# Two gate scalars loaded from another queue, and new instruction orders, in a gated attention and ternary FFN block

### What does this kernel compute?

```python
def block(x, ctx, g_xattn, g_ffn, w_gate, w_up, w_down, ln_weight):
    # x, ctx: (4, 256, 256) f32; w_gate, w_up: (1024, 256); w_down: (256, 1024)
    # fp8 attention product: x by rows of 128, ctx by 128x128 blocks
    def xattn(x, w):
        xq = quant_dequant_act_1x128(x)         # amax, scale to 448, e4m3fn, back
        wq = quant_dequant_weight_128x128(w)
        return jnp.einsum('emk,enk->emn', xq, wq)

    def bit_linear(x, w):                       # int8 rows, ternary weights
        s = 127 / jnp.clip(jnp.max(jnp.abs(x), -1, keepdims=True), 1e-5, None)
        sw = 1.0 / jnp.clip(jnp.mean(jnp.abs(w)), 1e-5, None)
        return jnp.einsum('bsh,oh->bso', jnp.round(x * s) / s,
                          jnp.clip(jnp.round(w * sw), -1, 1) / sw)

    def ffn(x):
        h = jax.nn.silu(bit_linear(x, w_gate)) * bit_linear(x, w_up)
        return bit_linear(rms_norm(h, ln_weight), w_down)

    x = x + jnp.tanh(g_xattn[0]) * xattn(layernorm(x), ctx)
    return x + jnp.tanh(g_ffn[0]) * ffn(layernorm(x))
```

### What was edited?

The two 4-byte gate loads leave the sync queue, where they stood between the first context half and x(2), and are issued by ScalarE behind its table load. The lists of GpSimd, ScalarE, VectorE and TensorE are reordered. Four steps change engines: centre_x(0) and centre_x1(1) go from ScalarE to GpSimd, centre_x1(0) from GpSimd to ScalarE, and move_q3(7) from ScalarE to VectorE, for which VectorE gets a function of its own. The diff below is cut: left out are reorderings of the part from about 30 us on, in which neighbouring steps change places by a few positions on all four engines.

```diff
--- before.py
+++ after.py
@@ -325,14 +325,9 @@
             def load_down():
                 sp.dma_start(w_sb[DOWN][:, :].rearrange("p (n f) -> p n f", n=K), wd_v).then_inc(d_w[DOWN], 16)
 
-            def load_gates():
-                sp.dma_start(gates_row[:, 0:1], g_xattn.unsqueeze(0)).then_inc(d_gates, 16)
-                sp.dma_start(gates_row[:, 1:2], g_ffn.unsqueeze(0)).then_inc(d_gates, 16)
-
             load_x_tile(0)
             load_x(1)
             load_ctx(0)
-            load_gates()
             load_x(2)
             load_x(3)
             load_ctx(1)
             ...
+            centre_x(0)
             root_1(0)
+            x_gains(0)
             scale_x(0)
-            x_gains(0)
             scale_ctx(0)
-            ctx_gain(0)
             centre_x(7)
             root_1(1)
-            weight_unit(GATE)
+            ctx_gain(0)
             attn_gain(0)
             scale_x(1)
             scale_ctx(1)
             attn_gain(1)
-            centre_x1(0)
+            weight_unit(GATE)
+            weight_unit(UP)
             ctx_gain(1)
             x_gains(1)
-            weight_unit(UP)
+            weight_unit(DOWN)
             attn_gain(2)
-            weight_unit(DOWN)
+            attn_gain(3)
+            centre_x1(1)
             root_2(0)
-            attn_gain(3)
             round_weights(DOWN)
             row_scales(0)
             root_2(1)
             ternary(DOWN)
+            quant_2(1)
             row_scales(1)
-            quant_2(1)
             add_x(6)
             root_2(2)
             add_x(7)
             ...
@@ -573,6 +569,8 @@
         def _(act):
             act.dma_start(x_sb[:, 1, :], x_v[:, 0, 1]).then_inc(d_x_second, 16)
             act.preload_act_table(ACT.Silu)
+            act.dma_start(gates_row[:, 0:1], g_xattn.unsqueeze(0)).then_inc(d_gates, 16)
+            act.dma_start(gates_row[:, 1:2], g_ffn.unsqueeze(0)).then_inc(d_gates, 16)
 
             def gates_tanh():
                 act.wait_ge(s_gates, 1)
             ...
-            centre_x(0)
             centre_x(1)
             centre_x(2)
             ctx_diagonal(0)
             halve_x(0)
+            gates_tanh()
             centre_x(4)
-            gates_tanh()
             centre_x(5)
+            centre_x(6)
             abs_sum(GATE)
             move_x(0)
-            centre_x(6)
+            ctx_diagonal(1)
             abs_sum(UP)
-            ctx_diagonal(1)
             move_ctx(0)
-            abs_sum(DOWN)
             round_weights(UP)
             move_weights(0)
+            abs_sum(DOWN)
             halve_ctx(1)
             halve_x(1)
-            centre_x1(1)
             move_weights(2)
+            centre_x1(0)
             move_weights(3)
             move_ctx(1)
             quant_2(0)
             ...
             move_q3(5)
             move_q3(6)
-            move_q3(7)
 
         @block.vector
         def _(dve):
@@ -979,6 +975,13 @@
                 dve.tensor_scalar(q3[:, t % 2, :], hw[:, t % HW_BUFS, :], inv3[:, t, 0:1], MAGIC, ALU.mult,
                                   ALU.add).then_inc(s_q3[t], 1)
 
+            def move_q3(t):
+                dve.wait_ge(s_q3p, t + 1)
+                if t >= 2:
+                    dve.wait_ge(s_dmm, t - 1)
+                dve.tensor_copy(q3T[:, t % 2].rearrange("p c m -> p (c m)").bitcast(F32),
+                                spare[t % 2]).then_inc(s_q3T[t], 1)
+
             def residual(t):
                 dve.wait_ge(s_dmm, t + 1)
                 dve.wait_ge(s_dgain, t + 1)
@@ -1000,53 +1003,53 @@
             ctx_amax(0)
             ...
+            ctx_column_max(0)
             x_aggr(4)
-            ctx_column_max(0)
             small_x(0)
-            x_aggr(5)
             x_stats(6)
             ctx_clip(0)
-            x_aggr(6)
+            x_aggr(5)
             ctx_invert(0)
             low_x(0)
+            x_stats(7)
+            x_aggr(6)
             ctx_amax(1)
-            x_stats(7)
             halve_ctx(0)
             small_ctx(0)
+            x_aggr(7)
             low_ctx(0)
+            ctx_column_max(1)
+            x_amaxes(1)
             weight_scale(GATE)
-            x_aggr(7)
             weight_invert(GATE)
-            ctx_column_max(1)
+            x_max(1)
             round_weights(GATE)
-            x_amaxes(1)
-            ternary(GATE)
             weight_scale(UP)
-            x_max(1)
             weight_invert(UP)
             x_invert(1)
+            ternary(GATE)
+            add_attn(0)
             ctx_clip(1)
-            add_attn(0)
+            x1_stats(0)
             ctx_invert(1)
+            ternary(UP)
             add_attn(1)
-            x1_stats(0)
+            x1_aggr(0)
             move_weights(1)
-            x1_aggr(0)
-            weight_scale(DOWN)
-            ternary(UP)
             x1_stats(1)
             small_ctx(1)
+            weight_scale(DOWN)
+            x1_aggr(1)
             weight_invert(DOWN)
-            x1_aggr(1)
             low_ctx(1)
             small_x(1)
             low_x(1)
+            add_attn(2)
             row_amax2(0)
-            add_attn(2)
+            x1_stats(2)
             row_max2(0)
-            x1_stats(2)
+            x1_aggr(2)
             row_invert2(0)
-            x1_aggr(2)
             add_attn(3)
             ...
@@ -1114,6 +1117,7 @@
             quant_3(7)
             residual(4)
             residual(5)
+            move_q3(7)
             residual(6)
             residual(7)
 
             ...
+            turn_ctx_max(1)
             weight_sum(GATE)
-            turn_ctx_max(1)
             turn_ctx(0)
             weight_sum(UP)
             spread_ctx_max(1)
             attn(0)
+            turn_weights(0)
             attn(1)
-            turn_weights(0)
+            attn(2)
             turn_weights(1)
+            turn_weights(2)
+            attn(3)
             weight_sum(DOWN)
-            attn(2)
-            attn(3)
-            turn_weights(2)
             turn_weights(3)
             turn_ctx(1)
             turn_x(1)
             ...
```

More of the change, by code:

```diff
@@ L543, in _ @@
             weigh_h(1)
+            centre_x1(7)
             root_2(3)
-            centre_x1(7)
             root_3(1)
             weigh_h(2)
+            root_3(2)
             weigh_h(3)
+            down_gains(0)
             row_scales(3)
-            down_gains(0)
-            root_3(2)
-            down_gains(1)
             root_3(3)
@@ L555, in _ @@
             root_3(4)
+            down_gains(1)
             weigh_h(5)
@@ L728, in _ @@
             centre_x1(4)
+            centre_x1(5)
             part_attn(7)
-            centre_x1(5)
             move_q2(1)
@@ L734, in _ @@
             quant_2(2)
+            move_weights(4)
+            gate(2)
             centre_x1(6)
-            gate(2)
-            move_weights(4)
             square_sum(1)
@@ L745, in _ @@
             move_down_sums()
+            gate(5)
             move_q3(0)
-            gate(5)
             square_sum(4)
@@ L752, in _ @@
             move_q3(1)
+            move_q3(2)
             gate(7)
+            scale_down(1)
             quant_3(3)
-            move_q3(2)
-            scale_down(1)
             square_sum(6)
+            scale_down(2)
             move_q3(3)
-            scale_down(2)
             quant_3(5)
@@ L1065, in _ @@
             row_amax2(2)
+            add_attn(7)
+            row_max2(2)
             x1_stats(6)
-            row_max2(2)
-            add_attn(7)
             row_invert2(2)
+            x1_stats(7)
             x1_aggr(6)
-            x1_stats(7)
             gated(1)
@@ L1074, in _ @@
             x1_aggr(7)
+            move_q2(2)
+            row_max3(0)
             gated(2)
-            row_max3(0)
-            move_q2(2)
             row_invert3(0)
@@ L1080, in _ @@
             row_amax2(3)
+            gated(3)
             row_max3(1)
             row_max2(3)
-            gated(3)
+            move_weights(5)
+            row_invert2(3)
+            h_amax(2)
             row_invert3(1)
-            row_invert2(3)
-            move_weights(5)
-            h_amax(2)
             gated(4)
-            h_amax(3)
             row_max3(2)
             move_q2(3)
+            h_amax(3)
             row_invert3(2)
+            row_max3(3)
             gated(5)
-            row_max3(3)
+            row_invert3(3)
             weigh_h(4)
-            row_invert3(3)
             residual(0)
@@ L1306, in _ @@
             up(0)
+            turn_q2(1)
             attn(7)
-            turn_q2(1)
             gate(1)
             up(1)
+            turn_weights(4)
             gate(2)
-            turn_weights(4)
+            turn_q2(2)
             up(2)
-            turn_q2(2)
+            turn_weights(5)
             gate(3)
@@ L1317, in _ @@
             gate(4)
-            turn_weights(5)
             turn_q3(0)
@@ L1324, in _ @@
             up(5)
+            gate(6)
             down(0)
```

(5 more changed lines are left out.)

### What does the profiler show before the change?

The page is one execution under the profiler, slowest core; times in us unless marked ns, Lnnn a source line. Parts: engine busy times, 40 slices in busy tenths (PEclk is TensorE's granted clock), DMA queues, the critical chain, the costliest instruction groups (busy, mean ns, idle before and its releaser), DMA issues.

```text
span 72.8 us, 1386 instructions
## 1 busy us (share of the span) xinstructions
PE 49.1 (67%) x400; PEld 33.7 (46%) x400; DVE 62.0 (85%) x155; ACT 55.3 (76%) x84; POOL 58.7 (81%) x89
## 2 busy tenths in 40 slices
PE   0000248999899555546883896939999996959940
PEld 0000028879786464422230542616564744848920
DVE  0197999889789998989999999899999998997440
ACT  3370075998899999694799999999999999973300
POOL 6816838739899998989999998999999989559900
DMA  0889999999200000000000000000000000000185
GB/s 9 285 253 292 336 365 364 347 401 414 104 0 5 9 0 0 5 0 0 0 0 0 5 0 0 0 0 9 0 0 0 0 0 5 0 0 9 62 334 180
DMA packets 5003, 6.90 MB, mean 95 GB/s; under 512 B 260, under 2 KB 3844, under 8 KB 4996
## 3 DMA queue, kind: packets, MB, share of 16 engines
q1 hardware_dynamic: 4852, 6.69, 27.0%
q10 hardware_dynamic: 144, 0.13, 0.5%
HBM read 5.77 MB, written 1.05 MB: 94 GB/s over the span
## 4 chain that ended last, share of the span: by engine, by line
POOL 29%; PE 17%; issue 15%; DVE 15%; DMA 12%; SPq 4%; ACT 4%; POOLq 0%; DVEq 0%
DMA wg_sb<-in_L_ffn_w_gate_dram 12%; POOL hw L479 5%; DVE amax L960 5%; DVE h L948 4%; PE ps_u L1227 4%; PE ps_d L1278 4%; POOL m L448 3%; ACT w_junk L608 3%; POOL c_v L398 3%; POOL x_v L389 3%; PE ps_x L1278 2%; PE ps_g L1227 2%; POOL x1c L452 2%; PE ps_spare L1256 2%; POOL w_tern L508 2%
## 5 line engine op out<-in xcount | busy, mean ns | idle before, releaser
L479 POOL TENSOR_TENSOR hw<-h,lnw 128x1024 f32<-128x1024 f32 x6 | 14.2, 2364 | 0.3 <-DVE m L966 0.2
L948 DVE SCALAR_TENSOR_TENSOR h<-ps_u,row_scale,silu 128x1024 f32<-128x1024 f32 x8 | 10.2, 1278 | 0.4 <-issue 0.4
L667 ACT ACTIVATE silu<-ps_g,row_scale 128x1024 f32<-128x1024 f32 x8 | 8.9, 1111 | 1.1 <-PE ps_g L1227 1.1
L1227 PE MATMUL ps_u<-wuT,q2T 128*128 128x512 f16 x32 | 8.2, 377 | 2.3 <-DVE h L948 2.1
L960 DVE TENSOR_REDUCE amax<-hw 128x1 f32<-128x1024 f32 x8 | 9.7, 1207 | 0.0
L1227 PE MATMUL ps_g<-wgT,q2T 128*128 128x512 f16 x32 | 8.2, 379 | 1.4 <-ACT silu L667 1.4
L675 ACT ACTIVATE h_sq<-h 128x1025 f16<-128x1025 f32 x8 | 8.5, 1066 | 0.1
L1134 PE MATMUL ps_x<-ident_f,c_pmax 128*32 128x128 f32 x4 | 1.2, 414 | 8.7 <-DVE c_pmax L836 8.7
L1278 PE MATMUL ps_d<-wdT,q3T 128*128 128x256 f16 x48 | 6.2, 272 | 1.0 <-DVE y L985 0.7
L691 ACT ACTIVATE q3T<-ps_spare 128x512 f32<-128x512 f32 x8 | 4.9, 608 | 2.4 <-PE ps_spare L1256 2.4
L774 DVE BATCH_NORM_STATS2 bn<-x_sb 128x6 f32<-128x256 f32 x8 | 3.1, 409 | 3.3 <-DMA x_sb<-in_x_dram 3.3
(11 more groups left out here) (129 smaller groups left out, 156.6 us busy)
## 6 DMA issues: line engine op xcount, KB each, us to landing
ctx_sb<-in_ctx_dram SPq DMA_DIRECT2D x2, 512.0 KB, 5.5
wg_sb<-in_L_ffn_w_gate_dram SPq DMA_DIRECT2D x1, 1024.0 KB, 8.4
wu_sb<-in_L_ffn_w_up_dram SPq DMA_DIRECT2D x1, 1024.0 KB, 10.9
wd_sb<-in_L_ffn_w_down_dram SPq DMA_DIRECT2D x1, 1024.0 KB, 11.7
x_sb<-in_x_dram SPq DMA_DIRECT2D x3, 256.0 KB, 4.6
out_dram<-y SPq DMA_DIRECT2D x3, 256.0 KB, 2.0
lnw<-in_L_ffn_ln_weight_dram SPq DMA_DIRECT2D x1, 512.0 KB, 9.8
out_dram<-y SPq DMA_DIRECT2D x2, 128.0 KB, 2.1
```

Source lines behind the costliest of these rows:

```text
L479: pool.tensor_tensor(hw[:, t % HW_BUFS, :], h[:, t % 3, 0:F], lnw[:, :], ALU.mult).then_inc(s_hw[t], 1)
L667: act.activation(silu[:, t % 2, :], ps_g[:, :], ACT.Silu, scale=row_scale[:, t, GATE:GATE + 1]).then_inc(s_silu, 1)
L948: dve.scalar_tensor_tensor(h[:, t % 3, 0:F], ps_u[:, :], row_scale[:, t, UP:UP + 1], silu[:, t % 2, :], ALU.mult, ALU.mult).then_inc(s_h, 1)
L1227: last = pe.matmul(ps[:, c * BANK:(c + 1) * BANK], q2T[:, (t // J) % 2, t % J, k, :], wT[:, k, c * BANK:(c + 1) * BANK], start=(k == 0), s ...
```

### What were the times without the change?

| what | value |
|---|---|
| time, median of 3 (lowest, highest) | 74.3 us (74.3, 74.58) |
| the profiled execution: its time, its span | 74.58 us, 72.8 us |
| busy, PE (TensorE matmul) | 49.1 us (67%) |
| busy, DVE (VectorE) | 62.0 us (85%) |
| busy, ACT (ScalarE) | 55.3 us (76%) |
| busy, POOL (GpSimd) | 58.7 us (81%) |
| chain that ended last, by share | POOL 29%, PE 17%, issue 15%, DVE 15%, DMA 12%, SPq 4%, ACT 4% |
| DMA engines busy, tenths, first 12 of 40 slices | 088999999920 |
| VectorE busy, tenths, first 20 of 40 slices | 01979998897899989899 |

### What was expected?

The prediction took a chain passing between all engines as the bound, VectorE busiest (62.0 of 72.8 us). Terms: 0.3 + 0.7 - 0.2 - 0.4 = 0.4 us off, so 73.9 us, range 73.0 to 75.1.

### What happened to the run time?

Faster: a run takes 0.56% less time than it did.

The changed kernel takes 74.19 us (median of 22 runs, 73.92 to 74.82) against 74.72 us for the kernel before (22 runs, 74.21 to 75.71). The ratio is 0.9944, 95% interval 0.992 to 0.9967: faster by 0.56%, or about 0.42 us. The ratio is taken over the faster executions alone, while the two medians, which lie 0.53 us apart, are of all 22. The profiled execution of the changed kernel took 74.16 us with a span of 72.4 us.

What follows compares the result with a forecast made beforehand.

Steps and rivals of the forecast that it cites:

- The sync queue issues x(2) and the weights 0.72 us earlier, and the weights land 0.3 us earlier.: Kernel start: without gate loads and two short gaps, sync issues 0.72 us earlier; with DMA nearly full, weights gain only 0.3.
- ScalarE pays nothing for the two issues.: Kernel start, ScalarE: its table load ends at 2.42 us and both gate-load issues fit before its first centring; no cost.
- The front gains 0.7 us by an earlier second root, a filled hole of 0.73 us and an earlier ternary step.: Before the first x1 root: earlier second x root, ternary(GATE) in VectorE's hole, ternary(UP) over 1 us earlier; about 0.7 gained.
- The reason given for the earlier root: GpSimd, second x root (1.63 us from 17.48): after the change it follows centre_x(7) directly, ahead of the context gain.
- 0.2 us for the x gain in the first chain, 0.4 us for GpSimd's run.: Losses: x_gains ahead of scale_x, 0.21 us in the first x chain; GpSimd's run to the first x1 root, 0.4.
- The centring: GpSimd's run up to the first x1 root keeps one centring of 1.03 us, now tile 1 instead of tile 0.
- The tail is even, the last move of the quantised h on VectorE included.: Kernel end: move_q3(7) goes to VectorE, under down(6); no gain or loss.
- the term for the front: Orders before the first x1 root: about 0.7 us gained, against 0.2 for the x chain and 0.4 for GpSimd's run.

### Why was the prediction right in its time and wrong in its reasons?

The kernel got faster by 0.42 us, and 0.4 had been forecast. The agreement is of the sum and not of its terms, and so it is luck: the time was not won where the prediction had it won.

**The main cause.** Three swaps fill waits of VectorE for GpSimd. On VectorE two steps whose inputs are ready now stand ahead of steps that need a square root from GpSimd: the statistics of tile 2 ahead of the first row maximum, and h of tile 3 (the product of silu(gate) and up) ahead of two row maxima. On GpSimd the centring of tile 7, for which VectorE waited, stands ahead of a root. With these three alone undone in the changed kernel the time went from a ratio of 0.9944 to one of 1.006 to the kernel before, 0.87 us (0.0116 of 74.7; each ratio was measured against its own runs of the kernel before, and the two intervals together allow about 0.55 to 1.2). Its trace says the same: from the first x1 root to the last addition to y it needs 41.91 us, the changed kernel 41.09 and the kernel before 41.63. Of the 0.82 us between the first two, 0.29 lie ahead of the first h (8.08 against 7.79), where the swapped statistics stand, and 0.53 behind it (33.83 against 33.30), where the other two swaps stand. In the kernel before, VectorE's wait for the centring, its maximum and three small maxima had kept back the h of tile 3, whose inputs were ready at 45.3 us, until 47.19; in the changed kernel it starts at 46.15. The page "PSUM — Partial Sum Buffer" of the Trainium skill, section "Engine vs sequencer instructions", says that the queues of ScalarE, VectorE and GpSimd are strict FIFO; the trace agrees, with 1.9 us between ready inputs and the start of that h, of which 0.5 went to a reduction already running (44.57 to 45.77) and 1.4 to the steps and waits listed ahead of it. Added alone to the kernel before, the three swaps took 0.44 us out of the same stretch of the trace, while by time that kernel could not be told from the one before (ratio 0.9978, 0.9939 to 1.0017); what is shown firmly is what they are worth inside the change.

**What the rest does.** The change without those swaps is slower than the kernel before, by 0.45 us (ratio 1.006, 1.0024 to 1.0096). In the two traces 0.20 us stand already at the first square root for x1 (28.57 against 28.37), but there single executions of kernels with the old front differ by more (28.10 to 29.11). A further 0.29 us lies between the first h and the last addition to y (33.83 against 33.54), and it arises between the h of tile 4 (13.74 us after the first against 13.78) and that of tile 5 (17.02 against 16.62). It belongs to the orders behind 30 us: the three kernels that have them need 3.20 to 3.28 us from the h of tile 4 to that of tile 5, the five with the old ones 2.84 to 2.94. Which of the later moves costs it was not separated. A candidate that is seen but not tested is that one more small maximum, itself behind a root, now stands ahead of the h of tile 5.

Step by step:

- *The sync queue issues x(2) and the weights 0.72 us earlier, and the weights land 0.3 us earlier.* The first half is right for x(2) (2.09 against 2.81; the gate weights were issued at 3.59 against 4.15). The second is wrong: the first sum of the gate weights started at 13.31 us after the change and 12.62 before, and the gate loads moved alone gave a ratio of 1.0016 (0.9978 to 1.0054). With unchanged loads that sum also started at 13.14 in another kernel (the two later swaps alone), so the 0.69 us later is no effect that can be claimed either; the earlier issue simply bought nothing that shows. The DMA engines were about nine tenths busy from the second slice of the profile to the tenth.
- *ScalarE pays nothing for the two issues.* Right: it was idle until 4.68 us. They did not even wait for the table load, but ran from 1.19 to 1.96 beside it.
- *The front gains 0.7 us by an earlier second root, a filled hole of 0.73 us and an earlier ternary step.* All three happened (root 16.16 against 17.48, addition 19.77 against 20.32, ternary 21.38 against 23.52), but 0.55 us reached the first addition, only 0.31 the second scaling of x on GpSimd (19.43 against 19.74), and the first x1 root started at 28.49 against 28.37. The term was sized at the place where it arises, not at the end of GpSimd's run that follows. The reason given for the earlier root, that it now follows the centring of tile 7 directly, was misread: it did so in the kernel before too. What changed is that this centring starts at 14.99 instead of 15.65 and that the small step between the two takes 0.19 us instead of 1.18.
- *0.2 us for the x gain in the first chain, 0.4 us for GpSimd's run.* The first was right: the first scaling of x starts at 7.83 instead of 7.63. The run of GpSimd from the second scaling of x to the root lasts 9.06 us instead of 8.63, 0.43 more. The size was right and the cause was not. The centring cost 0.48 us and not 1.03; what grew were the two scalings in this run, the second of x and the second of the context, 2.13 and 2.25 us instead of 1.90 each, and each began beside a ternary step of VectorE that the new order had moved there. So the moves counted as a gain for the front go with 0.58 us more on GpSimd. The lead of 0.31 us was gone before the root.
- *The tail is even, the last move of the quantised h on VectorE included.* Right: from the last h to the last addition to y 9.67 us against 9.66.
- *The step that failed for the sum:* the orders behind 30 us were treated as neutral. Two swaps among them (0.53 us) and the swapped statistics at 29 us (0.29) hold the whole gain; the term for the front, 0.7 less 0.6, left nothing at the first x1 root.

A second effect of the front is read from the traces and was not tested by itself: the first x1 root no longer follows the landing of the gate weights. With old fronts it followed their first sum one for one (sum at 12.62, 12.65, 13.14 and 13.36 us, root 15.75 or 15.76 us later each time; once, at 12.59, only 15.51 later, in an execution where TensorE turned the first context half in 1.70 us instead of 2.74). With the new front, in which ScalarE centres one more tile ahead of that sum, sums at 12.84, 13.04 and 13.31 gave roots at 28.39, 28.57 and 28.49. Counted from the start of GpSimd's first scaling of the context, ahead of both, those three roots came after 17.17, 17.16 and 17.22 us although the sum came after 1.62, 1.63 and 2.04; with the old front the roots came after 16.70 to 17.70 us. The runs fit that: the changed kernel's 22 lie within 0.9 us, the 22 of the kernel before within 1.5. No experiment held the landing of the weights fixed.

### What carries over to other kernels?

In a list that one engine works off in order, look at each wait for a slow small operation elsewhere (here a root of 0.56 to 0.71 us on GpSimd) and ask which later step already has its inputs; move that step in front. A lead won early is worth what is left of it at the end of the next long run of another engine, so follow it there before adding it to a sum. When a step moves, look also at what it then runs beside: here ternary steps moved into a free place of VectorE went with 0.58 us more on GpSimd. When runs spread by more than the effect, compare intervals between two steps of the traces, and see first how well an unchanged stretch repeats: from the first h to the last addition to y it was 0.02 us here, from the weight sum to the first x1 root 0.25.

### What did the runs show of the hardware?

The swaps added to the kernel before could not be told from no change by time (two: 0.9974, 0.9932 to 1.0017), while taking three out of the changed kernel cost 0.87 us. What a filled wait is worth depends on the orders around it: from the first h to the last y it was 0.38 us for the three in the old order (33.16 against 33.54) and 0.53 in the new one (33.30 against 33.83).

The same 24 matmuls that turn the first context half took 2.74 us in the kernel before and 1.50 in the changed one, both at a granted clock of 1.00. The timeline of the kernel before:

```profile
15.76 2.74 PE L1148 MATMUL ps_u<-ident,c_parts 128*128 128x128 f16 x24
```

And of the changed kernel, with the turn of the second half in the last line:

```profile
15.61 1.50 PE L1152 MATMUL ps_u<-ident,c_parts 128*128 128x128 f16 x24
...
25.96 2.72 PE L1152 MATMUL ps_g<-ident,c_parts 128*128 128x128 f16 x24 [1.02 <-DVE c_parts L825]
```

62 ns for 128 columns (2.1 columns per ns) fits the level of 2.4 GHz and 114 ns (1.1) that of 1.2 GHz, so a granted clock of 1.00 on the page did not mean that the matmuls ran at the upper level. Later the granted clock itself fell, in the changed kernel's window of 25 to 27 us to 0.58, where the second context turn took 2.72 us against 1.50; in the 2 us before it TensorE was busy for 1.23 us, and for 1.22 in the kernel before, whose clock stayed at 1.00. The first gate product still started at 32.56 against 32.65. ScalarE moved the turned context at 28.71 instead of 28.25, and that used up the 0.62 us for which it had stood idle ahead of the quantisation (29.81 against 29.90). A lower granted clock is no mark of the changed kernel either: 31 of 35 runs of the kernel before had a mean of 0.98 or less, and the six lowest, at 0.95, took 74.23 to 74.6 us, no more than its median of 74.62.

GpSimd's operations took longer where they ran beside certain VectorE steps. In the kernel before:

```profile
19.74 1.90 POOL L389 TENSOR_TENSOR x_v<-xc,x_inv 128x1024 f32<-128x1024 f32 x1
21.70 1.90 POOL L398 TENSOR_TENSOR c_v<-ctx_sb,c_inv 128x1024 f32<-128x1024 f32 x1
23.52 0.69 DVE L877 TENSOR_SCALAR w_tern<-w_int 128x2048 f16<-128x2048 int16 x1
23.56 0.71 POOL L420 TENSOR_TENSOR gain<-c_gain,x_gain 128x8 f32<-128x8 f32 x1
```

And in the changed kernel:

```profile
19.17 0.63 DVE L873 TENSOR_SCALAR w_tern<-w_int 128x2048 f16<-128x2048 int16 x1
19.43 2.13 POOL L384 TENSOR_TENSOR x_v<-xc,x_inv 128x1024 f32<-128x1024 f32 x1 [1.70 <-DVE x_inv L798]
```

The gain of 128x8 values took 0.71 us beside the ternary step and ended 0.06 us behind it; at 23.82 in the changed kernel, with no ternary step beside it, it took 0.20. The second x root (128x4 values) took 1.63 us in the kernel before and ended at 19.11, 0.05 us behind the ternary step there (18.39 to 19.06); in the changed kernel, beside a maximum of VectorE, it took 1.02. In the kernel before with the three swaps alone, the same root took 1.03 us, and it was the small step behind it that grew, to 0.52 us, and ended at 19.11, again just behind the ternary step (19.07). There a later ternary step also started in the middle of the scaling of the context, and then the scaling kept its 1.89 us and the ternary step took 0.97 instead of 0.69. The second scaling of x and the second of the context took 1.89 to 1.90 us in all five kernels with the old front and 2.12 to 2.31 us in all three with the new one, where a ternary step of VectorE was running when each began. That the VectorE step is the cause fits every one of these rows but was not tested by moving one step alone.
